# A macaron block on eight cores: the same instructions in another planned order

## The diff under test

Every instruction, its operands and its semaphore count stay as they are. The planner is altered: the priority of a step is one integer per single step (`LEAD`, some 1,090 of them) in place of a number per stage and kind; the durations of `PARTS` are changed for many kinds; the delay from one engine to another depends on the pair (`LAG`, `LATE`) in place of the sender alone; a TensorE step that follows another needs no delay; the start times of the GpSimd steps that fill constants are replaced by dependences on the `power` steps. Lists and banks come out of that planner.

```diff
-AHEAD = (42.62, -35.24, -226.65, -186.78, -280.42, 2609.9)
-NO_LEAD = (0,) * 6
-PREFER = {
-    "add_att": (41.68, 95.98, -45.99, -132.04, 39.01, 43.4), "all_odds": (-21.18, 88.6, 170.53, 185.83, 121.26,
...
+LEAD = {
+    "add_att": "-7330 28750",
+    "all_odds": "901 5120 -51349 26224",
...
+    "score_max": "-27782 -2698 -30511 -20433 -24200 -23400 -37883 -10275 -10611 -20063 -16929 -2603 -27400 -20060 -25182 "
...
 PARTS = {
-    "tensor": {"turn_x": ".29", "logits": ".44", "gate_proj": ".72",
-               "up_proj": ".72", "down_proj": ".95", "project": ".68", "turn_k": ".22", "turn_q": ".36",
-               "turn_m": ".33", "scores": ".25", "mix": ".25", "turn_v": ".45", "values": "1.49", "more_values": "1.49", "turn_o": ".37", "turn_ya": ".22", "out_proj": ".64"},
+    "tensor": {"turn_x": ".26", "logits": ".45", "gate_proj": ".705",
+               "up_proj": ".705", "down_proj": ".896", "project": ".67", "turn_k": ".18", "turn_q": ".35",
+               "turn_m": ".24", "scores": ".232", "mix": ".238", "turn_v": ".36", "values": "1.43", "more_values": "1.43", "turn_o": ".4",
+               "turn_ya": ".2", "out_proj": ".66"},
...
-SIGNAL = {"tensor": 0.24, "vector": 0.14, "scalar": 0.16, "gpsimd": 0.11}
+LAG = {"tensor": {"vector": 0.2, "scalar": 0.2, "gpsimd": 0.2}, "vector": {"tensor": 0.3, "scalar": 0.14, "gpsimd": 0.17},
+       "scalar": {"tensor": 0.3, "vector": 0.115, "gpsimd": 0.07}, "gpsimd": {"tensor": 0.13, "vector": 0.055, "scalar": 0.1}}
+LATE = {"hidden": 0.1, "score_max": 0.1}
 SELF = 0.11
 TABLE_LOAD = 1.3
 
-CLEARED = {"q": (9.0, 20.0), "v": (9.0, 60.0), "k": (20.0, 30.0)}
-LOADED = {"x": (3.1, 8.8), "small": 5.4, "expert": (5.0, 6.0, 7.4, 9.8, 11.2, 12.6, 13.9, 15.3, 16.7, 17.8), "att": 19.0}
+LOADED = {"x": (3.1, 8.8), "small": 5.4, "expert": (5.0, 5.8, 7.1, 9.9, 11.4, 12.6, 14.0, 15.3, 16.7, 17.8), "att": 19.0}
...
-        engine_of[key], start_from[key], ahead[key] = engine, at, AHEAD[stage] + PREFER.get(name, NO_LEAD)[stage]
+        engine_of[key], start_from[key], ahead[key] = engine, at, next(leads[name])
...
+    for name, earlier in (("make_blocks", ("power", 0)), ("make_rotary", ("power", 1)), ("make_gain", ("power", 1)),
+                          ("make_lambda", ("power", BATCH + 1))):
+        needs[name,].append(earlier)
...
     def signal(j, k):
-        return SELF if engine_of[j] == engine_of[k] else SIGNAL[engine_of[j]]
+        if engine_of[j] == engine_of[k]:
+            return 0.0 if engine_of[j] == T else SELF
+        return LAG[engine_of[j]][engine_of[k]] + (LATE.get(k[0], 0.0) if engine_of[j] == T else 0.0)
...
-        unheld = [ends[frees[u]] + SIGNAL[engine_of[frees[u]]] if u else 0.0 for u in held_by if u is None or frees[u] in ends]
+        unheld = [ends[frees[u]] + LAG[engine_of[frees[u]]][T] if u else 0.0 for u in held_by if u is None or frees[u] in ends]
...
-        for e in (G, T, S, V):
+        for e in (V, G, T, S):
```

More of the change, by code:

```diff
@@ L128 @@
 PARTS = {
-    "tensor": {"turn_x": ".29", "logits": ".44", "gate_proj": ".72",
-               "up_proj": ".72", "down_proj": ".95", "project": ".68", "turn_k": ".22", "turn_q": ".36",
-               "turn_m": ".33", "scores": ".25", "mix": ".25", "turn_v": ".45", "values": "1.49", "more_values": "1.49", "turn_o": ".37", "turn_ya": ".22", "out_proj": ".64"},
-    "scalar": {"load_table": ".2", "split_hi": ".52", "split_first_hi": ".29", "split_gate_hi": ".1", "split_att_hi": ".38",
[14 rows of a table removed]
-}
-SIGNAL = {"tensor": 0.24, "vector": 0.14, "scalar": 0.16, "gpsimd": 0.11}
+    "tensor": {"turn_x": ".26", "logits": ".45", "gate_proj": ".705",
+               "up_proj": ".705", "down_proj": ".896", "project": ".67", "turn_k": ".18", "turn_q": ".35",
+               "turn_m": ".24", "scores": ".232", "mix": ".238", "turn_v": ".36", "values": "1.43", "more_values": "1.43", "turn_o": ".4",
+               "turn_ya": ".2", "out_proj": ".66"},
+    "scalar": {"load_table": ".2", "split_hi": ".51", "split_first_hi": ".31", "split_gate_hi": ".1", "split_att_hi": ".38",
[14 rows of a table added]
+}
+LAG = {"tensor": {"vector": 0.2, "scalar": 0.2, "gpsimd": 0.2}, "vector": {"tensor": 0.3, "scalar": 0.14, "gpsimd": 0.17},
+       "scalar": {"tensor": 0.3, "vector": 0.115, "gpsimd": 0.07}, "gpsimd": {"tensor": 0.13, "vector": 0.055, "scalar": 0.1}}
+LATE = {"hidden": 0.1, "score_max": 0.1}
 SELF = 0.11
 TABLE_LOAD = 1.3
-CLEARED = {"q": (9.0, 20.0), "v": (9.0, 60.0), "k": (20.0, 30.0)}
-LOADED = {"x": (3.1, 8.8), "small": 5.4, "expert": (5.0, 6.0, 7.4, 9.8, 11.2, 12.6, 13.9, 15.3, 16.7, 17.8), "att": 19.0}
+LOADED = {"x": (3.1, 8.8), "small": 5.4, "expert": (5.0, 5.8, 7.1, 9.9, 11.4, 12.6, 14.0, 15.3, 16.7, 17.8), "att": 19.0}
 def plan():
@@ L161, in plan @@
     kinds = {}
-    stage = 0
+    leads = {name: map(int, values.split()) for name, values in LEAD.items()}
     def step(engine, name, *args, after=(), at=0.0, frees_bank=None):
         key = (name, *args)
-        engine_of[key], start_from[key], ahead[key] = engine, at, AHEAD[stage] + PREFER.get(name, NO_LEAD)[stage]
+        engine_of[key], start_from[key], ahead[key] = engine, at, next(leads[name])
         needs[key] = [k for k in after if k is not None]
@@ L177, in plan @@
     step(G, "make_ranks", at=0.8)
-    step(G, "make_blocks", at=CLEARED["q"][0])
-    step(G, "make_rotary", at=14.0)
-    step(G, "make_gain", at=14.0)
-    step(G, "make_lambda", at=60.0)
+    step(G, "make_blocks")
+    step(G, "make_rotary", at=LOADED["small"])
+    step(G, "make_gain", at=LOADED["small"])
+    step(G, "make_lambda", at=LOADED["small"])
     step(S, "load_table", after=[("make_ident",)])
@@ L280, in attention @@
         step(V, "add_att", b, after=[("out_proj", b)], frees_bank=("out_proj", b))
+    for name, earlier in (("make_blocks", ("power", 0)), ("make_rotary", ("power", 1)), ("make_gain", ("power", 1)),
+                          ("make_lambda", ("power", BATCH + 1))):
+        needs[name,].append(earlier)
     for f in range(BATCH):
-        stage = f
         norm(f, [], at=LOADED["x"][f])
@@ L287, in plan @@
     for b in range(BATCH):
-        step(G, "fill_q", b, after=[("normed", BATCH - 1), ("make_blocks",)], at=CLEARED["q"][b])
-        step(G, "clear_v", b, after=[("normed", BATCH - 1)], at=CLEARED["v"][b])
-    step(T, "turn_v", after=[("make_blocks",), ("make_ident",)], at=CLEARED["k"][0])
+        step(G, "fill_q", b, after=[("normed", BATCH - 1), ("make_blocks",)])
+        step(G, "clear_v", b, after=[("normed", BATCH - 1)])
+    step(T, "turn_v", after=[("make_blocks",), ("make_ident",)])
     for b in range(BATCH):
@@ L294, in plan @@
     for b in range(BATCH):
-        stage = BATCH + b
         norm(BATCH + b, [("collect", (b + 1) * NE - 1)])
@@ L298, in plan @@
     for f in range(BATCH, RUNS):
-        stage = BATCH + f
         norm(BATCH + f, [("add_att", f - BATCH)])
@@ L307, in parts_of @@
         if name == "collect" and ORDERS[0][k[1] % NE] == E:
-            found = [(0.34, "")]
+            found = [(0.35, "")]
         if name == "warm_up":
             found = [(WARM_MATMUL * WARM_UP[k[1]], "")]
+        if k == ("clear_v", 0):
+            found = [(0.59, "w"), (0.24, "b")] + found
         return found
```

## The computation

```python
x = x + 0.5 * ffn(layernorm(x))          # x: 16 x 256 x 128
x = x + attention(layernorm(x))
x = x + 0.5 * ffn(layernorm(x))          # same weights as the first

def ffn(x):                              # 8 experts, best 2 weighted per token, plus a shared one
    scores = softmax(x @ gate_w)
    w_per_expert = ...                   # top-2 weights, normalised, 0 elsewhere
    y = 0
    for e in range(8):
        hid = silu(x @ w_gate[e]) * (x @ w_up[e])              # 128 -> 256
        y = y + w_per_expert[:, e:e + 1] * (hid @ w_down[e])   # 256 -> 128
    return y + (silu(x @ ws_gate) * (x @ ws_up)) @ ws_down

def attention(x):                        # 16 query heads, 4 key heads, head size 8, causal
    q, k, v = ...                        # v gated by a sigmoid; q, k rms-normed and rotated
    a1 = causal_attn(q1, k1, v)          # first half of each head
    a2 = causal_attn(q2, k2, v)          # second half
    return concat([a1 - lp * a2, a1 + lp * a2]) @ Wo.T
```

## Where the time went without the edit

| | us |
|---|---|
| three runs | 151.5, 151.86, 152.17 |
| median | 151.86 |
| span of the profiled execution, slowest core | 149.4 |
| span, all cores | 148.8 to 149.4 |
| TensorE busy | 141.6 (95%) |
| VectorE busy | 117.2 (78%) |
| ScalarE busy | 80.7 (54%) |
| GpSimd busy | 26.9 (18%) |

### One profiled run, no edit

The page is one execution under the profiler, slowest core; times in us unless marked ns, Lnnn a source line. Parts: engine busy times, 40 slices in busy tenths (PEclk is TensorE's granted clock), DMA queues, the critical chain, the costliest instruction groups (busy, mean ns, idle before and its releaser), DMA issues.

```text
span 148.9 us, 3363 instructions; the slowest of 8 cores (148.8 to 149.4 us)
## 1 busy us (share of the span) xinstructions
PE 141.1 (95%) x1146; PEld 124.0 (83%) x1146; DVE 116.5 (78%) x383; ACT 80.5 (54%) x160; POOL 28.2 (19%) x101
## 2 busy tenths in 40 slices
PE   5999999899999997889999999999999999999992
PEld 4799999799999994565668586796699999999991
DVE  1378899987979999999909999619859896985473
ACT  4246779033431296599899997994333226312110
POOL 3788047002081007350100000200000020000000
PEclk9999999999999999999999999999999999999999
DMA  3799700000000000000000000000000000100001
GB/s 87 195 272 293 238 0 2 0 4 0 0 4 2 0 2 0 0 4 0 0 4 0 0 2 4 0 0 4 0 0 0 7 0 0 37 4 0 0 0 35
DMA packets 4144, 4.48 MB, mean 30 GB/s; under 512 B 544, under 2 KB 3104, under 8 KB 4128
## 3 DMA queue, kind: packets, MB, share of 16 engines
q1 hardware_dynamic: 4128, 4.27, 10.0%
HBM read 4.01 MB, written 0.26 MB: 29 GB/s over the span
## 4 chain that ended last, share of the span: by engine, by line
PE 75%; DVE 19%; issue 4%; POOL 0%; DVEq 0%; POOLq 0%
PE bank L1261 18%; PE bank L1205 10%; PE bank L1207 9%; PE bank L1206 9%; PE bank L1360 5%; DVE mx L1113 4%; PE bank L1201 4%; DVE hid L1008 3%; PE bank L1347 3%; PE bank L1343 3%; DVE x_sb L1027 3%; PE bank L1363 2%; PE bank L1344 2%; PE bank L1298 2%; PE bank L1330 1%
## 5 line engine op out<-in xcount | busy, mean ns | idle before, releaser
L1205 PE MATMUL bank<-x_hi,w_hi 128*128 128x256 f32 x144 | 43.4, 302 | 0.0
L1207 PE MATMUL bank<-x_lo,w_hi 128*128 128x256 f32 x144 | 40.3, 280 | 0.0
L1206 PE MATMUL bank<-x_hi,w_lo 128*128 128x256 f32 x144 | 40.3, 280 | 0.0
L1261 PE MATMUL bank<-w_raw,hid 128*128 128x128 f32 x288 | 37.4, 276 | 0.7 <-DVE x_sb L1027 0.7
L1261 PEld LDWEIGHTS bank<-w_raw,hid 128*128 128x128 f32 x288 | 34.7, 191 | 1.0 <-issue 0.9
L764 ACT ACTIVATE act_g<-bank 128x512 f32<-128x512 f32 x27 | 16.1, 602 | 29.2 <-PE bank L1207 28.8
L1008 DVE TENSOR_TENSOR hid<-act_g,bank 128x512 f32<-128x512 f32 x36 | 24.4, 680 | 6.4 <-PE bank L1207 5.2
L1113 DVE TENSOR_REDUCE mx<-bank 128x4 f32<-128x512 f32 (+1 forms) x40 | 25.7, 677 | 3.9 <-PE bank L1322 3.9
L1205 PEld LDWEIGHTS bank<-x_hi,w_hi 128*128 128x128 f32 x144 | 27.2, 189 | 1.2 <-issue 0.8
L1207 PEld LDWEIGHTS bank<-x_lo,w_hi 128*128 128x128 f32 x144 | 27.3, 190 | 0.0
L1206 PEld LDWEIGHTS bank<-x_hi,w_lo 128*128 128x128 f32 x144 | 27.2, 189 | 0.0
(11 more groups left out here) (155 smaller groups left out, 216.1 us busy)
## 6 DMA issues: line engine op xcount, KB each, us to landing
w_raw<-in_experts_dram SPq DMA_DIRECT2D x8, 256.0 KB, 6.3
w_raw<-in_experts_dram SPq DMA_DIRECT2D x11, 128.0 KB, 6.3
x_sb<-in_x_dram SPq DMA_DIRECT2D x2, 128.0 KB, 3.3
wa_raw<-in_att_w_dram SPq DMA_DIRECT2D x1, 176.0 KB, 6.1
out_dram<-x_sb SPq DMA_DIRECT2D x1, 128.0 KB, 3.7
out_dram<-x_sb SPq DMA_DIRECT2D x2, 64.0 KB, 1.6
small<-in_small_dram SPq DMA_DIRECT2D x1, 28.0 KB, 3.2
```

The lines of the kernel that those rows point to most:

```text
L1205: t_.matmul(o, a_hi, m_hi, start=start, stop=False)
L1206: t_.matmul(o, a_lo, m_hi, start=False, stop=False)
L1207: return t_.matmul(o, a_hi, m_lo, start=False, stop=stop)
L1261: ins = t_.matmul(down_of(c, j), hid[:, c % 3, tokens], w_raw[:, e, 2, h * P:(h + 1) * P], start=h == 0, stop=h == 1)
```

## A guess before measuring

TensorE was taken to bound the kernel, busy 141.6 of 149.4 us. Holes of 1.3, 2.4 and 1.5 us made 5.2; about half, 2.6 us, off 151.86 was given as 149.2 us, range 146.4 to 152.4.

## On the chip

Change in run time: -1.1%.

| | before | after |
|---|---|---|
| time, median of 4 runs (us) | 151.71 | 150.44 |
| lowest and highest (us) | 151.5, 152.17 | 149.75, 150.5 |
| span of the profiled execution, slowest core (us) | 149.4 | 148.7 |
| spans of the eight cores (us) | 148.8 to 149.4 | 146.7 to 148.7 |

The ratio is 0.9891, with a 95% interval of 0.986 to 0.9922: the kernel is 1.1% faster, 1.3 us of 151.71. In the profiled execution the mean core gained more, from 149.1 to 147.5 us, but the cores now end 2.0 us apart where they ended 0.6 us apart, and the time is that of the slowest. The planner's new table holds 703 priorities, one for each step that it orders (not some 1,090).

The account below looks back on a forecast made before the run.

Parts of the forecast that it names:

- a hole of 1.3 us: From 20 to 30 us: 78 matmuls run where 90 would, VectorE busy 9.53 of 10 us; about 1.3 us lost.
- the start and the tail: Both ends of the kernel: the start, bound by arriving weights, and the tail were to stay as they are.
- the hole of the attention: From 50 to 70 us, where the first attention starts: TensorE idle 2.4 us, read as VectorE's queue.
- a sum of 5.2 us: Three holes together: matmuls missing at 20 to 30 us (1.3), idle at 50 to 70 us (2.4), lost clock (1.5).
- about half of the 5.2 us: Whole kernel: the share of the holes expected back from the new order, 2.6 us.
- holding back expert matmuls: First FFN's expert matmuls, kept until the attention's small VectorE steps and row maxima run, would fill the holes.
- the price of the clock: Behind the attention's idle time: clock falls to 0.50 for 2 us; mean 0.85 over 10 us costs 1.5 us.
- the strongest way to a slower kernel: Another stage: wrong durations make in-order queues wait, a second hole costs 0.7 us idle, 1 us clock; 153.6 us; slower 0.21.
- the larger one, 3.9 us: From 50 to 70 us, first attention: TensorE's 2.4 us of idle time with 1.5 us of lost clock.

## Afterwards

### Why the forecast came out right in direction, and where it missed

**The main cause.** The kernel is 1.3 us faster (151.71 to 150.44 us, ratio 0.9891), and the larger part of that comes from PSUM banks that the new order frees earlier in the first FFN. In the old order VectorE worked out the first stage's routing weights as a block at 20.7 to 26.0 us, and only then collected the experts' outputs, so TensorE waited 0.7 us for a free bank at 26 us. The new order writes those weights at 21.0 us. TensorE's loss (its time beyond the quickest tenth of each kind of step) between 25 and 50 us fell from 1.7 to 0.6 us, 1.15 of the 1.6 us that the mean core won. With the new order only up to the first attention, and the old order behind it, the kernel took 150.34 us against 152.04, which is the whole gain. With twelve of the routing steps left out of the old order the wait at 26 us vanished, the loss from 25 to 50 us fell from 1.7 to 0.9 us and the time fell by 0.7 us; the rest of the front's gain has no run of its own. The old order up to the attention with the new one behind it also gained, 150.82 us against 152.04, with its loss from 50 to 70 us down from 9.0 to 8.1. The two gains do not add up in the whole change, and why is open. Which of the planner's changes (priorities, durations or delays) brought the better front was not tried either.

**Right: TensorE bounds the kernel, and only holes can be won.** The forecast read a hole of 1.3 us from 78 matmuls between 20 and 30 us where 90 would run. It was there, it was VectorE's queue, and it closed almost fully: 86 to 90 matmuls run there after the change. On most cores it was smaller than read: seven of eight ran 81 or 82 matmuls there before. The forecast held that the start and the tail stay as they are; the loss up to 25 us went from 8.0 to 8.2 us and that of the tail from 1.0 to 0.7.

**Missed: the hole of the attention.** The forecast took 2.4 us of idle time and 1.5 us of lost clock between 50 and 70 us as the larger part of a sum of 5.2 us, and expected about half of the 5.2 us back, by holding back expert matmuls until the attention's VectorE steps run. This step failed. TensorE's loss in that stretch went from 9.0 to 8.5 us. Before the attention's first transposes of keys the new order has all gate and up products and 15 of 18 down products of the first FFN done (the old one 16), so it holds back one down product more and nothing else. Nor is the hole simply VectorE's queue, though VectorE was busy 9.97 of 10 us there: with each row maximum reading half its tile, VectorE had 5.3 us less to do between 50 and 70 us and the loss fell by 0.9 us only. Two of TensorE's three longest waits there, 0.7 and 0.5 us, are for the second sequence's transposes and projection, whose inputs come through a chain over VectorE, GpSimd, TensorE and ScalarE. Whether an order with more expert matmuls in that stretch would fill it was not tried.

**Missed: the price of the clock.** The forecast charged 1.5 us for a granted clock of 0.85 over 10 us. Before the change three cores had a stretch of 3.4 us at half clock (0.50 of full speed, the level of 1.2 GHz) near 60 us, and they took 148.9, 149.2 and 149.4 us. The five that did not took 148.8 to 149.4. Over 14 executions of the old order the 18 cores whose mean clock was 0.989 or less took 149.3 us on average and the others 149.0. So it cost some 0.3 us in the old order; that TensorE was waiting for other engines in that stretch anyway is the likely reason. In the new order with the loads of eight experts' gate and up weights left out, TensorE's loss from 50 to 70 us was 8.9 us with the half clock and 8.5 us without. Nor did the half clock go away: it was on 18 of 112 cores in those 14 executions and is on 25 of 32 in four of the new order, where these cores took 147.7 us on average and the seven others 147.2.

**Missed: the slowest core.** The forecast reasoned on one core. In the profiled execution the mean core won 1.6 us, the slowest only 0.7 us (149.4 to 148.7). On the slowest core after the change a new hole of 0.8 us stood at 18.6 us. The forecast had named such a thing as the strongest way to a slower kernel: a tight plan whose in-order queues wait for each other. ScalarE's timeline on that core, core 1:

```profile
14.85 0.62 ACT L804 CAST w_hi<-w_raw 128x512 fp32r<-128x512 f32 x1 [0.75 <-DMA w_raw<-in_experts_dram]
15.38 1.01 ACT L846 CAST kb<-bank 128x1024 fp32r<-128x1024 f32 x1
17.35 0.62 ACT L804 CAST w_hi<-w_raw 128x512 fp32r<-128x512 f32 x1 [0.96 <-DMA w_raw<-in_experts_dram]
17.87 0.59 ACT L830 ACTIVATE act_g<-bank 128x512 f32<-128x512 f32 x1
```

and TensorE's on the same core:

```profile
19.43 1.16 PE L1327 MATMUL bank<-w_raw,hid 128*128 128x128 f32 x8 [0.79 <-DVE hid L1074]
```

The product for the `silu` at 17.87 us had its last matmul issued at 16.24 us, but the silu stands behind a cast whose weights landed late (that cast starts at 17.35 us here and at 15.36 us on core 0), and `hidden` and `down_proj` stand behind the silu. The Trainium skill, page "PSUM — Partial Sum Buffer", section "Engine vs sequencer instructions", says that the queues of ScalarE, VectorE and GpSimd are strictly first in, first out. The trace agrees, with 1.6 us between the issue of that last matmul and its silu.

Late loads hit the old front too: in the profile with the old front and the new rest one core, 149.5 us, lost 1.6 us between 12 and 25 us where most lost 0.4 to 0.8. With the loads of eight experts' gate and up weights left out, the new order's loss up to 25 us is 7.75 us on average instead of 8.2, and its time 149.83 us; the old order took 151.73 us so. Between these two the gap is 1.9 us, which is what the new order is worth when no such weight is late. But late weights do not explain the spread alone. The new order's cores end 2.0, 1.9, 0.9 and 2.2 us apart in its four executions, and still 1.3 to 1.9 us apart without those loads. With the new order only up to the attention they end 0.9 to 1.2 us apart, and in 14 executions of the old order 0.3 to 1.9, mostly near 0.9. So part of the spread goes with the new order behind the front, and its cause is open.

**The number.** 2.6 us were forecast and 1.3 measured (151.86 - 2.6 is 149.26, so 149.3 rather than 149.2 us). "About half" of 5.2 us was a guess with no row behind it. That the measured time lies within the range is in part luck: the small term of 1.3 us was won almost whole and the larger one, 3.9 us, hardly at all.

### What to carry to other kernels

With shared output banks, look for the step that frees them and follow it back: a few tiny operations ahead of it (here some dozen routing steps of 0.2 to 0.6 us each) can stop TensorE although neither engine's share of busy time looks bad. A busy engine beside a hole is not yet its cause: a run that takes load off it tells, and here 5.3 us less load in the stretch gave back 0.9 us. When a tight order waits for loads, read the spans of all cores and not of one: the two slowest cores of the profiled execution, 148.7 and 148.5 us, are those whose casts of the seventh expert's weights came last (17.3 and 17.0 us, against 15.2 to 15.7 on the others).

### What the runs showed of the hardware that was not expected

- A stretch of 3.4 us at half the granted clock near 60 us came on some cores and not on others of the same kernel in the same execution (in the profiled ones three of eight before, three after, one of them 6.8 us long, and one with the new front alone). How often it comes depends on the order behind the front: a mean clock of 0.989 or less on 18 of 112 cores with the old order, 25 of 32 with the new, 3 of 32 with the new front and the old rest. The cores with it took 0.3 us longer on average in the old order and 0.5 us in the new, where half of 3.4 us would be 1.7.
- The same queue of loads lands differently from core to core: the cast of the seventh expert's gate and up weights begins at 15.2 us on core 7 without a wait for the load, and at 17.35 us on core 1 after 0.96 us of waiting for it, in one execution of the new order.
- Halving what a row maximum reads from PSUM (512 to 256 columns) takes it from 683 to 418 ns, so by an estimate from these two means some 150 ns of each do not depend on the size (683 - 2 x (683 - 418) = 153 ns).
